# Second-weight folds and GpSimd order at the end of the first attention of a four-layer kernel

### What is the reference?

```python
def reference(x, ...):                       # x: (4, 1024, 128) float32
    x = x + attn_a(layernorm(x))             # linear attention by chunks of 128, 16 heads of 8
    x = x + ffn(layernorm(x))                # top 2 of 8 experts, 128 -> 512 -> 128
    x = x + attn_b(layernorm(x))             # softmax attention with a distance bias
    x = x + ffn(layernorm(x))                # the same feed-forward layer again

def attn_a(x):
    q, k, v = silu(x @ Wq), silu(x @ Wk), silu(x @ Wv)
    o = lightning_attn(split(q), split(k), split(v), s)
    mu, var = mean(o), variance(o)
    o = (o - mu) * rsqrt(var + EPS) * gamma + beta
    gate = sigmoid(x @ Wg1 @ Wg2)
    return o * gate @ Wo

def ffn(x):
    xn = layernorm(x) * ln_g + ln_b
    abel = gelu(xn @ abel_w + abel_b)
    tw, ti = top_k(xn @ gate_w_moe + gate_b_moe, 2)
    wdense = scatter(softmax(tw), ti)
    h = gelu(einsum('bsd,edf->besf', xn, w1) + b1)
    eo = einsum('besf,efd->besd', h, w2) + b2
    rot = expm(gens[0]) @ expm(gens[1]) @ expm(gens[2])
    nonabel = einsum('besd,bse->bsd', eo, wdense) @ rot
    g = sigmoid(concat([abel, nonabel]) @ mix_w + mix_b)
    return x + abel * (1 - g) + nonabel * g
```

### What does the change do?

Folds 5, 6 and 7 leave step 30. Fold 5 goes behind the centring product of the last part, folds 6 and 7 stand ahead of the ranking product of group 4, and ScalarE reads them in that order ahead of the tanh of group 4. On GpSimd the gate product of the last part, the root of group 4 and the root of the last part (`a_o_rstd`) stand ahead of the scatters of group 3, and the root of group 5 stands ahead of the third quarter of them. The output product of the last part goes ahead of the transposes of group 4, on TensorE and in VectorE's reads.

```diff
--- before.py
+++ after.py
@@ -385,7 +385,7 @@
         for at, T in (("statistics after", 27), ("roots", 28), ("normalise", 28), ("fx", 28), ("fa", 29), ("choose", 29), ("fc", 30)):
             A_ROUTE[3, at] = T
         A_ROUTE[4, "statistics after"] = 31
-        FOLDS = {28: (0, 1, 2), 29: (3, 4), 30: (5, 6, 7)}
+        FOLDS = {28: (0, 1, 2), 29: (3, 4)}
         EARLY = GROUP + 1
 
         def a_route(T, at):
@@ -425,7 +425,8 @@
             return jobs
 
         LAST = PARTS - 1
-        DRAIN = [("cen", LAST), ("var", LAST), ("b", LAST), ("fx", 4, 0), ("a", LAST), ("fa", 4, 0), ("fa", 4, 1), ("fc", 4, 0)]
+        DRAIN = [("cen", LAST), ("fold", 5), ("var", LAST), ("b", LAST), ("a", LAST), ("fx", 4, 0), ("fa", 4, 0), ("fa", 4, 1),
+                 ("fold", 6), ("fold", 7), ("fc", 4, 0)]
         A_ORDER = [j for T in range(FIRST_STEP, LAST_STEP) for j in a_jobs(T)] + DRAIN
         A_JOB = {j: at for at, j in enumerate(A_ORDER)}
         BY_SCALAR = ("xt", "k", "q", "v0", "v1", "g", "cen", "rot", "fold", "b2")
@@ -499,13 +500,13 @@
                 for part in range(3):
                     for g in a_route(T, f"scatter{part}"):
                         scatter(e, g, part, 3)
+            a_gate_o(e, LAST)
+            roots(e, 4)
+            a_o_rstd(e, LAST)
             scatter(e, 3, 0, GROUP)
-            roots(e, 4)
-            a_gate_o(e, LAST)
             scatter(e, 3, 1, GROUP)
-            a_o_rstd(e, LAST)
+            roots(e, 5)
             scatter(e, 3, 2, GROUP)
-            roots(e, 5)
             scatter(e, 3, 3, GROUP)
             scatter(e, 4)
 
@@ -540,7 +541,9 @@
                     if j in A_SREAD:
                         a_scalar_read(e, j)
             a_copy_o(e, LAST)
-            a_scalar_read(e, ("cen", LAST))
+            for j in DRAIN:
+                if j in A_SREAD:
+                    a_scalar_read(e, j)
             route_tanh(e, 4)
 
         def a_copy_o(e, n):
@@ -645,8 +648,8 @@
             a_vector_read(e, ("var", LAST))
             a_vector_read(e, ("b", LAST))
             route_normalise(e, 4, 0)
+            a_vector_read(e, ("a", LAST))
             a_vector_read(e, ("fx", 4, 0))
-            a_vector_read(e, ("a", LAST))
             a_read(e, "a", LAST)
             route_statistics(e, 5)
             route_variances(e, 5)
```

### What does the profiler show before the change?

How to read it: one execution, slowest core, us unless ns; L and a number is a source line. 1 busy time by engine, 2 the same in 40 slices (tenths; PEclk the granted TensorE clock), 3 DMA queues, 4 the chain that set the end, 5 groups by cost and what they waited for, 6 DMA issues and landing times. The chain is left out here.

```text
span 1366.6 us, 26362 instructions
## 1 busy us (share of the span) xinstructions
PE 1102.0 (81%) x8218; PEld 640.3 (47%) x8219; DVE 786.6 (58%) x2391; ACT 761.8 (56%) x1155; POOL 398.8 (29%) x387
## 2 busy tenths in 40 slices
PE   4898887862888983689999999999999863889880
PEld 2566555551777872222333233323333322778770
DVE  3768778765466546764345545554444534556446
ACT  2232222115454540478999888988899882454540
POOL 3223362754244442011001104110400522344431
PEclk9999898875899996799999999999999985999995
DMA  7010000126333335433300321032100134333336
GB/s 237 2 50 1 10 27 4 63 68 224 113 126 129 112 130 152 65 48 109 108 1 1 114 105 36 1 113 104 36 1 1 36 124 136 118 123 122 118 101 196
DMA packets 79051, 114.99 MB, mean 84 GB/s; under 512 B 14672, under 2 KB 53872, under 8 KB 78000
## 3 DMA queue, kind: packets, MB, share of 16 engines
q1 hardware_dynamic: 65888, 89.26, 20.1%
q0 software_dynamic: 9088, 20.00, 4.3%
q10 hardware_dynamic: 3984, 4.55, 1.7%
HBM read 56.39 MB, written 39.08 MB: 70 GB/s over the span
## 5 line engine op out<-in xcount | busy, mean ns | idle before, releaser
L2061 PE MATMUL pairC<-EX,V9b 128*9 128x512 f32 x2048 | 273.7, 607 | 4.5 <-DVEq L1988 2.0
L1189 POOL DMA_INDIRECT placed<-YG,DTI x156 | 152.4, 977 | 229.4 <-DVE YG L1318 197.6
L1734 ACT ACTIVATE EX<-pairA 128x1024 f32<-128x1024 f32 x171 | 179.0, 1047 | 21.2 <-DVE pairA L1947 14.1
L1734 ACT ACTIVATE EX<-pairJ 128x1024 f32<-128x1024 f32 x171 | 178.9, 1046 | 20.9 <-DVE pairJ L1947 14.6
L1734 ACT ACTIVATE EX<-pairB 128x1024 f32<-128x1024 f32 x170 | 177.9, 1046 | 21.7 <-DVE pairB L1947 17.2
L936 POOL DMA_INDIRECT routed<-XNR,DI x128 | 125.8, 982 | 194.5 <-DVE XNR L1072 159.6
L1422 PE MATMUL pairC<-w2r,HT 128*128 x1248 | 154.7, 277 | 3.9 <-issue 3.1
L1422 PEld LDWEIGHTS pairC<-w2r,HT 128*128 128x128 f32 x1248 | 149.3, 192 | 12.8 <-issue 10.2
L1214 ACT ACTIVATE XGT<-pairJ,lnbT,lngT 128x256 f32<-128x256 f32 x78 | 44.0, 564 | 146.0 <-PE pairJ L1405 146.0
L1255 ACT ACTIVATE HT<-pairA,WT 128x256 f32<-128x256 f32 x208 | 85.3, 471 | 60.8 <-PE pairA L1412 60.5
L1412 PE MATMUL pairA<-XGT,WT 128*128 128x256 f32 x416 | 102.7, 391 | 0.0
(11 more groups left out here) (360 smaller groups left out, 2059.5 us busy)
## 6 DMA issues: line engine op xcount, KB each, us to landing
WT<-W SPq DMA_DIRECT2D x78, 258.0 KB, 2.4
XG<-routed SPq DMA_DIRECT2D x78, 144.0 KB, 2.3
O<-placed SPq DMA_DIRECT2D x6, 1056.0 KB, 10.0
QB<-spreadQ SPq DMA_DIRECT2D x12, 512.0 KB
KAb<-spreadK SPq DMA_DIRECT2D x12, 512.0 KB
spreadQ<-QS SPq DMA_DIRECT2D x9, 512.0 KB, 5.0
spreadK<-QS SPq DMA_DIRECT2D x9, 512.0 KB, 5.1
W<-in_w_dram SPq DMA_DIRECT2D x2, 2048.0 KB, 8.6
```

Source lines behind the costliest of these rows:

```text
L1189: e.indirect_dma_start(out=placed, out_offset=bass.IndirectOffsetOnAxis(ap=DTI[:, k, a:a + 1], axis=0), in_=YG[:, k, a, :], in_offset=None ...
L1734: e.activation(EX[:, N % 6, :], pairs3[N % 3][:, :], ACT.Exp).then_inc(b_exp, 1)
L2061: last = e.matmul(bank[6 + U % 2][PART * r:PART * r + D + 1, :], VB[:, i % 2, g, R * s + r, :], EX[:, (2 * T + r // 2) % 6, 512 * (r % 2): ...
```

### How long did it take before?

| what | value |
|---|---|
| median of three runs | 1364.65 us (1364.21 to 1366.47) |
| the profiled execution, its own time | 1368.49 us |
| its span | 1366.6 us |
| PE busy | 1102.0 us, 81% |
| DVE busy | 786.6 us, 58% |
| ACT busy | 761.8 us, 56% |
| POOL busy | 398.8 us, 29% |

### Faster or slower?

New time over old: 0.996, so close to no change.

The changed kernel took 1363.09 us (median of 15 runs, 1357.65 to 1369.65). The kernel before, run beside it, took 1368.73 us (15 runs, 1361.6 to 1373.35), where its first three runs had given 1364.65. The ratio is 0.996, with a 95% interval of 0.9942 to 0.9978: 0.40% faster, about 5.5 us. The profiled execution took 1364.56 us, with a span of 1362.7 us.

A forecast was written before the change was run, and what follows sets the result against it. It took one dependent chain, from the last values product to the first tile load, to set the end, with TensorE binding before the last addition. The addition 5.3 us earlier gave 1364.65 - 5.3 = 1359.3 us, range 1357.2 to 1362.3.

The forecast's parts named there:

- The forecast change, 5.3 us: Whole kernel: the last addition to X starts 5.3 us earlier, and routing, first tile load and end move by as much.
- the term 1364.65 us: Starting level, the time of the kernel before, from which 5.3 us was subtracted to give 1359.3 us.
- With three folds gone from ahead of it, the values product starts near 283.8 us: Last values product on TensorE: start near 283.8 instead of 288.01 us, about 4 us earlier.
- The last square, on ScalarE, ends near 289.2 us: Square of the last part: end near 289.2 instead of 292.16 us, the low clock taking some back.
- The last addition was late because its root stood behind scatters on GpSimd: Kernel before: addition started at 301.30 us after a root issued only at 299.58, because scatters stood ahead of it.
- Gate and both roots follow the square and end near 293.5 us: GpSimd: gate, root 4 and last root, together 4 us, follow the square directly and end near 293.5 us.
- TensorE then binds: Centring to output product: some 9 us at low clock from about 286.7, end near 295.7; addition at about 296 us.
- What follows keeps its length: After the last addition: routing, group 5's first scatter (326.17) and tile load (340.32) all move by 5.3 us.
- Folds 6 and 7 fit into TensorE's wait for the experts' choice: TensorE: both folds, 3.8 us, fit that wait; last fold stored near 305 us.
- the weight loads are early enough: Weight load stays at about 304.69 us; all loads land by 325, ahead of need.
- The rival, by which late folds and colliding loads eat the gain: Late folds delay group 4's ranking and tanh, loads collide with last scatters: 2 us more, 1367 us; slower 0.04.
- Later stages shift unchanged: Stages after the first tile load keep their length, so the end moves by 5.3 us to 1359.3 us.

The follow-up runs named there:

- run 15: Not a run's label but a count: the kernel before, with no edit, run 15 times beside the changed kernel; median 1368.73 us.

### Why was the prediction right about the gain and wrong about the time?

**The main cause.** The kernel became 0.40% faster (ratio 0.996, interval 0.9942 to 0.9978; 0.9959 when repeated, 0.9937 to 0.9981) because the chain that ends in the first tile load of the feed-forward layer became 5.1 to 6.2 us shorter. Measured from the end of the last mask product to that load, it went from 57.8 us to 51.6 and 52.7 us in two traces. In it the last chunk's mask product on VectorE leads to the values product on TensorE (its scores times its values), to the copy, the centring and the square of the result, to the gate product and the last root on GpSimd, and to the last addition to X. Two things shortened it, each worth about half, with some overlap: three folds no longer stand ahead of the last values product (moved alone they gained 3.5 us; putting them back into the full change cost 2.8 us), and the last addition to X no longer waits, neither for its root behind scatters on GpSimd nor for its product behind transposes on TensorE (these two together 3.3 us without the folds).

**The forecast change, 5.3 us, was right in size.** Measured: 5.5 us by the ratio. That it agrees so closely is partly luck, as two of its steps, given below, were wrong: what held the last addition in the kernel before, and what would hold it after.

**The time was wrong, and the step that failed is the level it was taken from: the term 1364.65 us in 1364.65 - 5.3 = 1359.3 us, some 4 us too low.** The prediction subtracted 5.3 us from 1364.65 us, the median of three runs, and gave a range up to 1362.3 us. The changed kernel's median was 1363.09 us; from the level of 1368.73 us the same forecast gives 1363.4 us. The unchanged kernel, run 15 times beside it, had a median of 1368.73 us and runs from 1361.6 to 1373.35 us; on the chip of most of the experiments it was 1369.85 us in 29 runs. The profiled execution, recorded beside those three runs, had already taken 1368.49 us. Three runs within 2.3 us of each other had looked like a level known to a microsecond. The traces show where the spread arises, in stretches that no edit touched: the end of the last mask product lay between 279.57 and 284.79 us in the eight traces of this study, and the stretch from the first tile load to the end took 1026.3 to 1029.9 us.

**Step by step:**

- *With three folds gone from ahead of it, the values product starts near 283.8 us.* It started at 284.05. Right.
- *The last square, on ScalarE, ends near 289.2 us instead of 292.16, as the low clock takes some back.* It ended at 289.80, so 6.9 us behind the mask product against 9.6 before, and 8.1 us behind it in the second trace of the changed kernel. Right in kind, short in size: the folds had stood in the stretch of low clock after TensorE's 2.9 us of idle time, and with the folds gone the values product itself (1.83 and 1.94 us against 1.08) and the next product (2.01 and 2.08 against 1.16) stand there. Of the 4 us by which the values product came earlier, 2.7 and 1.5 us were left at the square.
- *The last addition was late because its root stood behind scatters on GpSimd.* That was one of two reasons, and not the one that ended last. In the kernel before the root was ready at 300.62 us, but the output product, behind the transposes on TensorE, ended at 299.35 + 1.91 = 301.26 us, and the addition at 301.30 us was released by it:

```profile
299.35 1.91 PE L838 MATMUL pairB<-Woa,OG 128*128 128x128 f32 x8
...
301.30 1.13 DVE L734 SCALAR_TENSOR_TENSOR X<-pairB,orstd,X 128x128 f32<-128x128 f32 x4 [0.90 <-PE pairB L838]
```

  So the product was the latest input already, and this is why the GpSimd order alone gained only 0.8 us.
- *Gate and both roots follow the square and end near 293.5 us.* They ended at 294.16, right but for 0.7 us.
- *TensorE then binds, with some 9 us at the low clock from the centring to the output product.* This term was mis-sized, and TensorE did not bind. It took 5.2 us (287.66 to 292.86), since the granted clock was back at full by then: 0.95 of 2.4 GHz over 287 to 293 us and 1.00 over 293 to 303 us, where the kernel before had 0.52 over 293 to 303. The two rows from 293 to 303 us, the kernel before first, the granted clock third from the end:

```profile
293.00:303.00 10.00, 6.67 (x31) 6.15 (x31) 6.48 (x23) 0.00 (x0) 8.76 (x8) 0.52 0.12 38
293.00:303.00 10.00, 4.03 (x30) 3.50 (x30) 8.37 (x43) 1.61 (x4) 8.39 (x9) 1.00 0.27 92
```

  The addition came at 294.66, right behind the normalising of group 4 on VectorE, which had waited for the root of group 4, and after its own root was ready at 294.16. Relative to the mask product that is 7.0 us earlier than before in this trace and 5.8 us in the second, not 5.3.
- *The swap of output product and transposes.* The prediction put no price on it. With the transposes alone put back ahead of the product in the changed kernel, the stretch was 2.7 to 3.7 us longer: the addition then started at 299.82 us, 3.6 us after its root was ready, because on TensorE the product stood behind transposes that waited 2.9 us for their rows and then ran at the low clock. In the changed order VectorE's read of the transposes follows the addition instead and gives back 0.6 us, between the addition's end and the statistics.
- *What follows keeps its length.* From the statistics to the first tile load it took 37.9 us before and 38.1 and 38.0 us after. Right.
- *Folds 6 and 7 fit into TensorE's wait for the experts' choice and the weight loads are early enough.* The folds took 1.05 and 1.16 us instead of the 1.9 each assumed; the tanh of group 4 waited for VectorE and not for them. The weight load was issued at 303.19 us, before at 304.69. Right. The rival, by which late folds and colliding loads eat the gain, did not happen.
- *Later stages shift unchanged.* The traces don't show it: from the first tile load to the end it took 1026.3 us before and 1028.2 us in both traces of the changed kernel, while the other variants lay between 1026.6 and 1029.9. Within it, from the start of the first exponential of the second attention to the start of the last multiplication of its keys by their signs, the three traces in which the folds and the GpSimd order were both changed took 424.2 to 424.7 us and the five others 421.8 to 422.8. The change acts nowhere near. The granted clock fell below full there for moments: cut into eight stretches of 54 us, the last seven have means of 1.00, 0.97 or 0.94, and what is missing to 1.00 adds up to 0.09 in each of the three traces and to 0.03 to 0.06 in the five others. Eight traces can't tell a cost of 2 us from chance here, and this stays open; the ratio holds whatever it is, as it is of the whole time.

**The parts do not add.** The GpSimd order alone gained 0.8 us, since the output product behind the transposes then held the addition; the swap alone was not run, but with the folds moved and GpSimd's order old it gained nothing (55.2 us with it, in a trace with a longer stretch of low clock, and 54.3 without). The pair gained 3.3 us without the folds. Yet with any one of the three put back into the full change, 1.7 to 3.7 us were lost. Part of that spread is likely the clock: over TensorE's first work around and behind the last mask product the granted clock stayed at half for 3.4 us in five of the eight traces and for 6.8 us in three, and the two traces of the changed kernel, one of each kind, are 1.1 us apart. Compared at equal length of that low stretch, putting back the folds cost 2.8 us (54.45 against 51.63), the GpSimd order 2.5 us (55.22 against 52.72) and the order of product and transposes 2.7 us (55.37 against 52.72). These are single traces each, so tenths of a microsecond mean little. The addition waits for three inputs, so it moves only as far as the latest of them.

On the clock, the Trainium skill, page "TensorE: Matmul & The Clock Gate", section "Part 1: The HAM clock gate", says that the array runs at half rate unless activity has released the gate, and that the moment of the change differs from run to run of the same kernel. Both traces of the changed kernel agree with this: around the same idle time of 2.9 us the low stretch lasted 3.4 us in one and 6.8 us in the other, ending 4.7 and 6.3 us behind the mask product, and the square's end came 6.9 and 8.1 us behind it.

### What carries over to other kernels?

When an operation waits for several inputs on different engines, list when each is ready and what stands ahead of each in its in-order queue; moving one input alone may gain almost nothing and be half the gain together with the others. Filler work that stands behind an idle gap pays for the low TensorE clock; taken away, the useful product behind it paid instead here, so count on part of its time only (here 1.5 of 3.6 us and 2.7 of 4.3 us in two traces). A row of the trace names which input came last; read it before pricing another one (here it named the product and not the root). For a change of a few microseconds in a thousand, forecast the ratio, and measure the level over many runs before putting a narrow range around an absolute time.

### What did the runs show of the hardware?

- Around 2.9 us of idle TensorE the granted clock fell to half, and it stayed there for different times in two executions of the same program: 3.4 us (284.2 to 287.6 us) and 6.8 us (284.3 to 291.1 us). In the first it fell 1.0 us after TensorE had taken up work again (283.17 us), in the second 0.8 us before (285.10 us). The values product took 1.83 and 1.94 us for it, against 1.08 us at the full clock, and the centring product 1.02 and 1.37 us.
- The output product of the last part ran at the low clock (1.71 to 1.91 us) in every trace but the two of the full change, where it took 1.06 us each time. There it followed the beta product at once and TensorE had idled for no more than about 0.4 us at a time since the centring; in the others TensorE had idled for 1.3 us or more shortly before, or was still at the low clock. That the order of the work caused this is likely from the rows, and was not isolated.
